# One triangular solve over all 128 partitions on VectorE instead of two over 64 partitions on VectorE and GpSimd

### What is the reference?

```python
def _forward(hidden_states, Wq, Wk, Wv, conv_q, conv_k, conv_v, Wf1, Wf2, Wb, A_log, dt_bias, Wg, bg, norm_w, Wo):
    q = _short_conv(hidden_states @ Wq, conv_q).reshape(B, T, H, DK)
    k = _short_conv(hidden_states @ Wk, conv_k).reshape(B, T, H, DK)
    v = _short_conv(hidden_states @ Wv, conv_v).reshape(B, T, H, DV)
    q, k = _l2norm(q) * SCALE, _l2norm(k)
    ...
    def step(S, inp):
        qt, kt, vt, gt, bt = inp
        S = S * jnp.exp(gt)[..., None]
        err = jnp.einsum('bhk,bhkv->bhv', kt, S)
        delta = bt[..., None] * (vt - err)
        S = S + kt[..., None] * delta[:, :, None, :]
        return (S, jnp.einsum('bhk,bhkv->bhv', qt, S))
    _, o = jax.lax.scan(step, S0, (tm(q), tm(k), tm(v), tm(g_eff), tm(beta)))
    y = o * jax.nn.silu((hidden_states @ Wg + bg).reshape(B, T, H, DV))
    y = y * jax.lax.rsqrt(jnp.mean(y * y, -1, keepdims=True) + EPS) * norm_w
    return y.reshape(B, T, H * DV) @ Wo
```

### What does the change do?

Only VectorE solves, once, over all 128 partitions, again between the taps of value blocks 3 to 7. Its start waits for four loads of gram matrices, one for each two blocks, in place of one of two. The mixing matrices go to HBM in one transfer and come back in four, and only output block 0 waits for them. GpSimd adds all halves of the products, those of blocks 4 to 7 too, and no longer solves; it still takes the square roots.

```diff
-    SOLVES = 2
-    HR = P // SOLVES
+    LOADS = 4
+    ROWS = P // LOADS
     SCALE = float(DH) ** -0.5
...
     LAG_O, LAG_GATE, LAG_SQ, LAG_Z, LAG_Y = 0,0,1,2,3
-    POOL_HALVES = K8 // 2
-    FACTORS, FACTOR_STEP = 3, 8
+    FACTORS = 3
     OUT_STEP = 17
...
-    def add_halves(eng, k, q):
-
-        wait(eng, s_gsum, 2 * (k - 1) if k > 1 else 0)
-        eng.wait_ge(s_prod, 4 * k + q + 1)
-        eng.tensor_tensor(pairs[:, k % 2, q, :], prod[:, q % 2, 0, :], prod[:, q % 2, 1, :], ALU.add).then_inc(s_half, 1)
-
-    def halved_by(eng, k):
-        return (lambda q: add_halves(eng, k, q)) if (eng is nc.gpsimd) == (k < POOL_HALVES) else (lambda q: None)
+    def add_halves(pool, k, q):
+
+        wait(pool, s_gsum, 2 * (k - 1) if k > 1 else 0)
+        pool.wait_ge(s_prod, 4 * k + q + 1)
+        pool.tensor_tensor(pairs[:, k % 2, q, :], prod[:, q % 2, 0, :], prod[:, q % 2, 1, :], ALU.add).then_inc(s_half, 1)
...
-    def factors(half):
-
-        pr, done, dve = slice(HR * half, HR * half + HR), s_solve[half], nc.vector
-        dve.wait_ge(s_ar[half], 16)
-        flat = a_bh[pr, :, :, :].rearrange("p s a t -> p (s a t)")
-        dve.tensor_tensor(kk[pr, 0, :], flat[:, 0:(T - 1) * (2 * T + 1) + 1:2 * T + 1], eps6[pr, :], ALU.add).then_inc(done, 1)
-        dve.wait_ge(done, 1)
-        dve.reciprocal(kk[pr, 2, :], kk[pr, 0, :]).then_inc(done, 1)
-        dve.wait_ge(done, 2)
-        dve.tensor_tensor(kk[pr, 3, :], kk[pr, 2, :], beta[pr, :], ALU.mult).then_inc(done, 1)
-
-    def solve(eng, half):
-
-
-
-        pr, done = slice(HR * half, HR * half + HR), s_solve[half]
-        if eng is nc.vector:
-            factors(half)
-            yield
-        eng.wait_ge(done, FACTORS)
-        lines = a_bh[pr, :, :, :].rearrange("p s a t -> p s (a t)")
-        eng.tensor_tensor(lines, lines, kk[pr, 3, :].unsqueeze(2).broadcast_to([HR, T, 2 * T]), ALU.mult).then_inc(done, 1)
+    def solve(dve):
+
+
+
+        dve.wait_ge(s_ar, 16 * LOADS)
+        flat = a_bh[:, :, :, :].rearrange("p s a t -> p (s a t)")
+        dve.tensor_tensor(kk[:, 0, :], flat[:, 0:(T - 1) * (2 * T + 1) + 1:2 * T + 1], eps6[:, :], ALU.add).then_inc(s_solve, 1)
+        dve.wait_ge(s_solve, 1)
+        dve.reciprocal(kk[:, 2, :], kk[:, 0, :]).then_inc(s_solve, 1)
+        dve.wait_ge(s_solve, 2)
+        dve.tensor_tensor(kk[:, 3, :], kk[:, 2, :], beta[:, :], ALU.mult).then_inc(s_solve, 1)
+        yield
+        dve.wait_ge(s_solve, FACTORS)
+        lines = a_bh[:, :, :, :].rearrange("p s a t -> p s (a t)")
+        dve.tensor_tensor(lines, lines, kk[:, 3, :].unsqueeze(2).broadcast_to([P, T, 2 * T]), ALU.mult).then_inc(s_solve, 1)
         count = FACTORS + 1
         for r in range(T - 1, 0, -1):
-            shape = [HR, r, T - r]
-            prods = outer[pr, 0:r * (T - r)].rearrange("p (s t) -> p s t", t=T - r)
+            shape = [P, r, T - r]
+            prods = outer[:, 0:r * (T - r)].rearrange("p (s t) -> p s t", t=T - r)
             yield
-            eng.wait_ge(done, count)
-            eng.tensor_tensor(prods, a_bh[pr, 0:r, 0, r].unsqueeze(2).broadcast_to(shape),
-                              a_bh[pr, r, 1, r:T].unsqueeze(1).broadcast_to(shape), ALU.mult).then_inc(done, 1)
+            dve.wait_ge(s_solve, count)
+            dve.tensor_tensor(prods, a_bh[:, 0:r, 0, r].unsqueeze(2).broadcast_to(shape),
+                              a_bh[:, r, 1, r:T].unsqueeze(1).broadcast_to(shape), ALU.mult).then_inc(s_solve, 1)
             yield
-            eng.wait_ge(done, count + 1)
-            eng.tensor_tensor(a_bh[pr, 0:r, 1, r:T], a_bh[pr, 0:r, 1, r:T], prods, ALU.subtract).then_inc(done, 1)
+            dve.wait_ge(s_solve, count + 1)
+            dve.tensor_tensor(a_bh[:, 0:r, 1, r:T], a_bh[:, 0:r, 1, r:T], prods, ALU.subtract).then_inc(s_solve, 1)
             count += 2
         yield
-        eng.wait_ge(done, count)
-        eng.wait_ge(s_root[half], 1)
-        eng.wait_ge(s_prod, 4 * (K8 - 1))
-        eng.tensor_tensor(m_bh[pr, :, :], a_bh[pr, :, 1, :], kk[pr, 1, :].unsqueeze(2).broadcast_to([HR, T, T]),
-                          ALU.mult).then_inc(s_mix[half], 1)
-        eng.wait_ge(s_mix[half], 1)
-
-    def roots(pool, half):
-
-        pr = slice(HR * half, HR * half + HR)
-        pool.wait_ge(s_solve[half], 1)
-        pool.tensor_tensor(kk[pr, 1, :], kk[pr, 0, :], half_col[pr, :], ALU.pow).then_inc(s_root[half], 1)
-        pool.wait_ge(s_root[half], 1)
+        dve.wait_ge(s_solve, count)
+        dve.wait_ge(s_root, 1)
+        dve.wait_ge(s_prod, 4 * K8)
+        dve.tensor_tensor(m_bh[:, :, :], a_bh[:, :, 1, :], kk[:, 1, :].unsqueeze(2).broadcast_to([P, T, T]),
+                          ALU.mult).then_inc(s_mix, 1)
+        dve.wait_ge(s_mix, 1)
+
+    def roots(pool):
+
+        pool.wait_ge(s_solve, 1)
+        pool.tensor_tensor(kk[:, 1, :], kk[:, 0, :], half_col[:, :], ALU.pow).then_inc(s_root, 1)
+        pool.wait_ge(s_root, 1)
...
-            for half in range(SOLVES):
-                for e in range(2 * half, 2 * half + 2):
-                    sp.wait_ge(s_gev, e + 1)
-                    for j in range(4):
-                        r = 32 * e + B * j
-                        sp.dma_start(g_dram[r:r + B, :, :].rearrange("b s c -> s b c"),
-                                     g_sb[32 * j:32 * j + 32, e % 2, :].rearrange("s (b c) -> s b c", c=2 * T)).then_inc(s_gw[e], 16)
-                for e in range(2 * half, 2 * half + 2):
-                    sp.wait_ge(s_gw[e], 16 * 4)
-                r = HR * half
-                sp.dma_start(a_bh[r:r + HR, :, :, :].rearrange("p s a t -> p (s a t)"),
-                             g_dram[r:r + HR, :, :].rearrange("r s c -> r (s c)")).then_inc(s_ar[half], 16)
-            for half in range(SOLVES):
-                r, n = HR * half, HR // GB
-                sp.wait_ge(s_mix[half], 1)
-                sp.dma_start(m_dram[r:r + HR, :, :].rearrange("r s t -> r (s t)"),
-                             m_bh[r:r + HR, :, :].rearrange("r s t -> r (s t)")).then_inc(s_mw[half], 16)
-                sp.wait_ge(s_mw[half], 16)
-                sp.wait_ge(s_cleared, 1)
-                for b4 in range(GB):
-                    sp.dma_start(bd[T * b4:T * b4 + T, n * half:n * half + n, T * b4:T * b4 + T],
-                                 m_dram[r + b4:r + HR:GB, :, :].rearrange("n s t -> s n t")).then_inc(s_bd[half], 16)
+            def load_grams(e):
+                sp.wait_ge(s_gw[e], 16 * 4)
+                sp.dma_start(a_bh[ROWS * e:ROWS * e + ROWS, :, :, :].rearrange("p s a t -> p (s a t)"),
+                             g_dram[ROWS * e:ROWS * e + ROWS, :, :].rearrange("r s c -> r (s c)")).then_inc(s_ar, 16)
+
+            for e in range(LOADS):
+                sp.wait_ge(s_gev, e + 1)
+                for j in range(4):
+                    r = ROWS * e + B * j
+                    sp.dma_start(g_dram[r:r + B, :, :].rearrange("b s c -> s b c"),
+                                 g_sb[32 * j:32 * j + 32, e % 2, :].rearrange("s (b c) -> s b c", c=2 * T)).then_inc(s_gw[e], 16)
+                load_grams(e)
+            sp.wait_ge(s_mix, 1)
+            sp.dma_start(m_dram.rearrange("r s t -> r (s t)"), m_bh[:, :, :].rearrange("r s t -> r (s t)")).then_inc(s_mw, 16)
+            sp.wait_ge(s_mw, 16)
+            sp.wait_ge(s_cleared, 1)
+            for b4 in range(GB):
+                sp.dma_start(bd[T * b4:T * b4 + T, :, T * b4:T * b4 + T],
+                             m_dram[b4:P:GB, :, :].rearrange("n s t -> s n t")).then_inc(s_bd, 16)
...
             pool.tensor_scalar(wo2[:, :, :], wo2[:, :, :], cols[:, 2:3], SCALE, ALU.mult, ALU.mult).then_inc(s_wo2, 1)
-            for k in range(POOL_HALVES):
+            for k in range(K8):
                 for q in range(4):
-                    halved_by(pool, k)(q)
-            pool.wait_ge(s_sig, 2)
-            roots(pool, 0)
-            for step in solve(pool, 0):
-                pass
-            roots(pool, 1)
+                    add_halves(pool, k, q)
+            roots(pool)
             for s in range(OUT_STEP, STEPS):
...
                 for k in past(LAG_O):
-                    if k % (K8 // SOLVES) == 0:
-                        pe.wait_ge(s_bd[k // (K8 // SOLVES)], 16 * GB)
+                    if k == 0:
+                        pe.wait_ge(s_bd, 16 * GB)
                     pe.wait_ge(s_v, k + 1)
...
-            second = solve(dve, 1)
+            solving = solve(dve)
             for s in range(STEPS):
...
                 for k in now(LAG_GRAM):
-                    halves = halved_by(dve, k)
                     decayed(k, 0)
                     decayed(k, 1)
-                    halves(0)
-                    halves(1)
                 for k in now(LAG_SCAN):
...
                         scan_decays(k, 1)
-                if s == FACTOR_STEP:
-                    factors(0)
                 for k in now(LAG_TAP):
...
                     decayed(k, 3)
-                    halved_by(dve, k)(2)
```

(12 more changed lines are left out.)

### Where does the old version spend its time?

The page is one execution under the profiler, slowest core; times in us unless marked ns, Lnnn a source line. Parts: engine busy times, 40 slices in busy tenths (PEclk is TensorE's granted clock), DMA queues, the critical chain, the costliest instruction groups (busy, mean ns, idle before and its releaser), DMA issues. The chain is left out here.

```text
span 434.2 us, 5398 instructions; the slowest of 8 cores (413.3 to 434.2 us)
## 1 busy us (share of the span) xinstructions
PE 371.1 (85%) x1690; PEld 258.5 (60%) x1690; DVE 274.5 (63%) x638; ACT 224.5 (52%) x426; POOL 226.5 (52%) x317
## 2 busy tenths in 40 slices
PE   0999899989989979997769999998975678699854
PEld 0534664445645547574549888887754567699722
DVE  0436136967557766401868888989757999535675
ACT  1456665757969724613477876675132245322142
POOL 5668986779854752405334222109888910246210
PEclk9999999999999988886678888887869688668865
DMA  5895200610000050000089210020130110110000
GB/s 142 283 298 103 103 2 0 150 50 2 0 12 1 1 171 23 0 2 0 9 195 321 97 23 3 9 66 5 22 74 1 29 19 2 27 22 2 1 2 24
DMA packets 22074, 24.87 MB, mean 57 GB/s; under 512 B 10454, under 2 KB 19950, under 8 KB 20382
## 3 DMA queue, kind: packets, MB, share of 16 engines
q1 hardware_dynamic: 22046, 24.53, 20.8%
HBM read 22.48 MB, written 2.03 MB: 56 GB/s over the span
## 5 line engine op out<-in xcount | busy, mean ns | idle before, releaser
L441 PE MATMUL xa_wide<-xa_wk,xa_ctxT 128*128 128x512 f32 x128 | 62.8, 614 | 0.0
L540 ACT ACTIVATE xa_sq<-xa_wide 128x1024 f32<-128x1024 f32 (+1 forms) x38 | 38.6, 1020 | 19.3 <-PE xa_wide L441 18.2
L734 POOL TENSOR_TENSOR xa_rk<-xa_rk,top_minus_half 128x16 f32<-128x16 f32 x16 | 46.6, 2912 | 1.3
L585 DVE TENSOR_REDUCE xa_ssk<-xa_sq 128x8 f32<-128x1024 f32 x32 | 38.9, 1214 | 12.3 <-ACT xa_sq L540 12.3
L1224 PEld LDWEIGHTS da_banks<-da_kq,da_kx 128*128 128x128 f32 x256 | 37.7, 229 | 5.9 <-issue 4.0
L1224 PE MATMUL da_banks<-da_kq,da_kx 128*128 128x128 f32 x256 | 38.6, 317 | 1.8 <-DVE da_prod L1502 1.8
L1480 DVE SCALAR_TENSOR_TENSOR da_kq<-da_banks,dw_taps,da_kq 128x248 f32<-128x248 f32 (+2 forms) x96 | 37.1, 457 | 1.0 <-ACT da_kq L1377 0.9
L1203 PE MATMUL da_banks<-da_xnT,da_wvg 128*128 128x256 f32 x128 | 36.5, 448 | 0.3 <-ACT da_kq L1439 0.3
L1203 PEld LDWEIGHTS da_banks<-da_xnT,da_wvg 128*128 128x128 f32 x128 | 28.5, 230 | 6.3 <-issue 1.0
L441 PEld LDWEIGHTS xa_wide<-xa_wk,xa_ctxT 128*128 128x128 f32 x128 | 22.3, 195 | 16.6 <-issue 16.3
L1172 POOL TENSOR_TENSOR da_pairs<-da_pairs,da_kq 128x512 f32<-128x512 f32 x8 | 10.1, 1265 | 40.2 <-ACT da_kq L1439 20.3
(11 more groups left out here) (295 smaller groups left out, 859.4 us busy)
## 6 DMA issues: line engine op xcount, KB each, us to landing
dw_wk<-in_L_xattn_Wq SPq DMA_DIRECT2D x1, 2048.0 KB, 13.7
xa_wo<-in_L_xattn_Wo SPq DMA_DIRECT2D x1, 2048.0 KB, 20.0
dw_wq<-in_L_attn_Wq SPq DMA_DIRECT2D x1, 2048.0 KB, 11.7
dw_wk<-in_L_attn_Wk SPq DMA_DIRECT2D x1, 2048.0 KB, 10.7
da_wo<-in_L_attn_Wo SPq DMA_DIRECT2D x1, 2048.0 KB, 12.1
da_wvg<-in_L_attn_Wv SPq DMA_DIRECT2D x1, 2048.0 KB, 18.1
da_wvg<-in_L_attn_Wg SPq DMA_DIRECT2D x1, 2048.0 KB, 20.2
dw_wk<-in_L_ffn_w SPq DMA_DIRECT2D x2, 704.0 KB
```

The source lines that it names most:

```text
L441: mm = pe.matmul(out, ctxT[:, use[1], i * P:(i + 1) * P], wk[:, cols], start=True, stop=True)
L540: act.activation(sq[0:rows, n % 2, :], values, ACT.Square).then_inc(s_sq, 1)
L585: dve.tensor_reduce(dst[:, 8 * half:8 * half + 8], sq[0:rows, n % 2, :].rearrange("p (h d) -> p h d", d=DH), AX.X, ALU.add).then_inc(s_red, 1)
L734: pool.tensor_tensor(rk[:, at, :], rk[:, at, :], minus_half[:, 0:H], ALU.pow).then_inc(s_rk, 1)
```

### What were the times without the change?

| quantity | value |
| --- | --- |
| time, three runs | 420.01 us (419.12 to 422.13) |
| span of the profiled execution, slowest core (6) | 434.2 us |
| span of core 0, core 4 in it | 418.2 us, 413.3 us |
| mean granted TensorE clock, cores 0, 4, 6 | 0.911, 0.937, 0.846 |
| busy on core 6: PE, DVE, ACT, POOL | 85%, 63%, 52%, 52% |
| core 0: GpSimd between 285 and 329 us | busy 38.99 of 44 us |
| core 0: output blocks 0, 1, 2, 3 and 7 start on PE | 349.94, 358.54, 361.81, 368.54, 385.49 us |
| load of the gram matrices, two of 256 KB | 5.0 us to landing |
| mixing matrices to HBM, two; from HBM, four per half | 2.9 us; 2.3 us to landing |

### What happened to the run time?

The edit saved 1.5% of the run time.

The changed kernel takes 414.64 us (median of 4 runs, 414.35 to 415.25), the kernel before 420.55 us in the same rounds (419.12 to 422.13): the ratio is 0.985, with a 95% interval of 0.982 to 0.987. It is 1.5% faster, where 429 us and a slower kernel had been predicted.

What follows compares the result with a forecast made beforehand. VectorE and TensorE were taken to bound queries and keys together, VectorE pacing what follows, TensorE's outputs ending the layer. Output 1 9.5 us later gave 420 + 9.5 = 429.5, less half a microsecond of pipeline fill: 429 us, between 424.5 and 433.

Steps and rivals of the forecast that it cites:

- the same durations: VectorE's solve: the same instructions over twice the partitions were assumed to last as long as before.
- GpSimd's solve was not what the end waited for: End of the layer: dropping GpSimd's solve counted as no gain, since the first output starts on the first half at 349.94 us.
- VectorE's relief in the queries and keys: Queries and keys, 270 to 300 us: VectorE loses 8.9 us of additions and 1 us of factors; gain only TensorE's idle 4.4 us.
- The single wait for the one solve: Output 0 waits for the whole solve, starting near 363.5 us; output 1 follows about 4.5 us later, at 368, not 358.5.
- the 1 us that had been added for twice the bytes: Four transfers back from HBM before output 0: 1 us added to 2.3 us to landing, for twice the bytes.
- keep their distances: Outputs behind output 1: spacing was to stay as before, so output 1's 9.5 us delay carries to the end.

### Why was the prediction wrong?

**The main cause: the solve on VectorE got 13.1 us shorter, from 48.1 to 35.0 us, where the prediction assumed the same durations.** The prediction was 429 us, 9 us slower; measured were 414.6 us beside 420.5. The step that failed is the one that kept the length of the solve. It had said: "VectorE's solve has the same instructions over twice the partitions; I assume the same durations." An instruction with nothing beside it does last the same (0.42 us for 252 elements on 64 or 128 partitions). What changed is what stands around them.

- 6.8 us is the range of partitions. The solve's instructions over partitions 64 to 127 alternated with taps over 0 to 127, and at each of 57 changes VectorE started the next one 0.03 us after the end of the last; with all at 128 partitions it starts 0.08 us before that end. It is the start of the range: factor instructions over partitions 0 to 63 overlapped the 128-partition instructions on both sides by 0.07 to 0.09 us. Putting the eliminations alone back to partitions 64 to 127 lengthened the solve from 35.0 to 41.9 us, and the kernel took 423.8 us.
- 5.8 us is GpSimd. Its solve ran beside VectorE's, and VectorE's instructions with two inputs in SBUF took longer beside it (one of 220 elements took 2.13 us in place of 0.39, beside a GpSimd instruction of 1.91). With such GpSimd work put back on a buffer that nothing reads, the solve took 40.8 us and the kernel 423.0 us. The prediction said that GpSimd's solve was not what the end waited for. That was true of its result, and missed what its running did to VectorE.

The two were measured one at a time. With both put back, and the additions of halves too, the solve took 46.0 us, so together they gave 11.0 of the 13.1 us. The GpSimd work put back was a copy that lacked the old solve's last product and the gate of output 0, which in the kernel before had lengthened two of VectorE's instructions by 1.7 and 1.0 us.

The trace of the kernel before had both: eliminations of over 2 us beside GpSimd's, and a start-to-start distance of 0.50 us behind a tap of 0.47, where instructions over all partitions in the queries and keys started ahead of the end of the one before.

The other steps:

- VectorE's relief in the queries and keys was put at 4.4 us; the solve starts 4.8 us sooner. The way was right, VectorE paced that stretch, and the size near, in part by luck. With the additions put back alone the solve started 3.0 us later and not 4.8. They took 6.7 us there, against 9.0 us in the kernel before, where GpSimd's solve ran beside them and single ones took up to 1.7 us; so here too part of the gain is GpSimd's solve, which the sum had at nothing, and part the three factor instructions (0.7 us) that are gone.
- The single wait for the one solve was put at 8.1 us from the last product to output 0 and 4.5 us to output 1. On core 4 it took 8.0 and 5.8 us. The mechanism was right: the four transfers back landed 3.4 us after their issue in place of 2.3, the 1 us that had been added for twice the bytes. The whole is 1.3 us dearer than forecast, behind output 0, where TensorE ran at 1.2 GHz. With the solve made slow again (46.0 us, with both causes and the additions put back) output 1 came 14.0 us later than before on core 0 and the kernel took 437.3 us, 3.5% slower, so the loss that was forecast is real; it was outweighed.
- The outputs behind output 1 were to keep their distances: wrong by 3.5 us. Outputs 1 to 7 took 24.3 us on core 4 and take 20.8. Before, TensorE idled 4.2 us ahead of the last transposes, and the clock fell to 1.2 GHz from 358 to 368 us, with outputs 1 and 2 in it. Now the longer idle time lies ahead of output 0, the half-clock stretch covers output 0 and the last gate projection, and the clock is back at 2.4 GHz from 356 us. In the kernel before, with the old gap filled with 38 transposes that nothing reads, the clock was not at 1.2 GHz there on any core; three cores had the same 20.8 us, and five had another, shorter half-clock stretch from 363 to 366 us on and 24.1 to 25.6 us. With 20 transposes, which left 2.0 us of the gap, it fell as before on seven cores.

The sum on core 4, from the first scan to output 1: solve 4.8 us sooner and 13.1 us shorter, then 8.0 + 5.8 us to output 1 (356.42, which is 13.85 behind 342.57). Before, output 1 came 1.55 us ahead of the solve's end (357.48 against 359.03). That is -4.8 - 13.1 + 13.85 + 1.55 = -2.5 us at output 1; with -3.45 us over outputs 1 to 7 it makes -5.95 us, and the median time fell by 5.9 us. That these agree so well is in part chance: the median is of the slowest core, and the whole span of core 4 fell by 4.7 us.

What stays open: in the kernels with one part put back the time rose by 2 to 3 us more than the solve's end came later. On the cores that ended last there, outputs 1 to 7 took 25.6 to 26.9 us, with a stretch of half clock at outputs 2 and 3 and a granted clock of 0.81 behind it, where seven of the changed kernel's cores take 20.8; what brings that stretch was not isolated.
